# The order of the second gram product and the second projection on TensorE, and of the matching copy and square on ScalarE

**Profile.** How to read it: one execution, slowest core, us unless ns; L and a number is a source line. 1 busy time by engine, 2 the same in 40 slices (tenths; PEclk the granted TensorE clock), 3 DMA queues, 4 the chain that set the end, 5 groups by cost and what they waited for, 6 DMA issues and landing times.

```text
span 689.8 us, 10502 instructions
## 1 busy us (share of the span) xinstructions
PE 581.6 (84%) x3465; PEld 499.1 (72%) x3465; DVE 514.0 (75%) x1042; ACT 451.7 (65%) x1077; POOL 406.0 (59%) x421
## 2 busy tenths in 40 slices
PE   3868777978889986999889977999799949996888
PEld 3656666867778875887768866887788839885665
DVE  3699999798769996777779977888588967770341
ACT  0468878787687675777777766777777756763223
POOL 6777777777777777777777777777776100000000
PEclk9999999898999998999999998999999988998999
DMA  6122113111113212111122121111122110001000
GB/s 216 25 59 54 45 46 120 46 46 45 38 47 80 49 41 71 38 45 45 36 57 76 46 77 36 45 46 46 28 56 47 28 46 12 18 20 51 1 0 0
DMA packets 37699, 33.23 MB, mean 48 GB/s; under 512 B 20593, under 2 KB 29553, under 8 KB 37391
## 3 DMA queue, kind: packets, MB, share of 16 engines
q1 hardware_dynamic: 24335, 18.92, 9.5%
q0 software_dynamic: 13312, 13.66, 9.1%
HBM read 22.03 MB, written 0.01 MB: 32 GB/s over the span
## 4 chain that ended last, share of the span: by engine, by line
PE 59%; ACT 15%; DVE 12%; issue 11%; SPq 1%; DMA 1%; ACTq 0%; DVEq 0%
PE ps_b L565 17%; PE ps_z L490 12%; PE ps_y L480 6%; PE ps_u L469 5%; PE ps_t L454 5%; PE ps_y L481 4%; DVE var_y L940 3%; ACT upair L675 2%; ACT ysq L682 2%; ACT ushift L676 2%; PE ps_b L548 2%; PE ps_t L446 2%; DVE tvec L947 2%; PE ps_b L558 1%; ACT embt L664 1%
## 5 line engine op out<-in xcount | busy, mean ns | idle before, releaser
L394 POOL DMA_INDIRECT emb<-in_table,ids x416 | 404.8, 973 | 129.0 <-issue 125.2
L490 PE MATMUL ps_z<-tvec 128*128 128x136 f32 x1024 | 147.2, 289 | 4.5 <-DVE tvec L947 1.7
L490 PEld LDWEIGHTS ps_z<-tvec 128*128 128x128 f32 x1024 | 139.1, 198 | 13.0 <-issue 3.5
L940 DVE TENSOR_REDUCE var_y<-ysq 128x16 f32<-128x512 f32 x128 | 84.9, 682 | 43.0 <-ACT ysq L682 41.2
L480 PE MATMUL ps_y<-upair,wg_hi 128*128 128x512 f32 x128 | 62.5, 488 | 53.0 <-issue 47.2
L694 ACT ACTIVATE gram_now<-ps_z 128x512 f32<-128x512 f32 x128 | 76.0, 593 | 43.9 <-PE ps_z L490 40.2
L913 DVE TENSOR_TENSOR upair<-ps_u,upair 64x512 fp32r<-64x512 f32 x128 | 88.2, 689 | 11.0 <-ACT ushift L676 6.4
L947 DVE TENSOR_TENSOR tvec<-ps_y,rstd_y 128x512 f32<-128x512 f32 x128 | 88.5, 691 | 4.4
L682 ACT ACTIVATE ysq<-ps_y 128x512 f32<-128x512 f32 x128 | 73.3, 593 | 27.9 <-PE ps_y L481 27.9
L469 PE MATMUL ps_u<-mix,scaled 128*128 128x192 f32 (+4 forms) x512 | 84.9, 311 | 0.0
L675 ACT ACTIVATE upair<-ps_u 64x512 fp32r<-64x512 f32 x128 | 75.7, 591 | 10.6 <-PE ps_u L469 8.0
(11 more groups left out here) (159 smaller groups left out, 913.8 us busy)
## 6 DMA issues: line engine op xcount, KB each, us to landing
gram_all<-gram_now SPq DMA_DIRECT2D x256, 32.0 KB
emb<-in_table,ids POOLq DMA_INDIRECT x416, 2.4
dense<-in_dense SPq DMA_DIRECT2D x8, 512.0 KB, 3.8
extra_all<-extra_now SPq DMA_DIRECT2D x64, 32.0 KB
feat<-in_Wl SPq DMA_DIRECT2D x1, 1280.0 KB, 8.5
feat<-in_W SPq DMA_DIRECT2D x1, 1280.0 KB, 6.9
zn<-in_W SPq DMA_DIRECT2D x1, 512.0 KB, 9.4
ids<-in_ids SPq DMA_DIRECT2D x1, 208.0 KB, 2.4
```

The lines of the kernel that those rows point to most:

```text
L394: nc.gpsimd.indirect_dma_start(emb[it % 2][:, i, g, :], None, a["table"], bass.IndirectOffsetOnAxis(ap=ids[:, it, g, i:i + 1], axis=0),).t ...
L490: mm = pe.matmul(ps_z[:, t // 2, (t % 2) * TW:(t % 2 + 1) * TW], tv[:, 0:4 * PJ], tv, start=True, stop=True)
L940: V.tensor_reduce(var_y[:, g, :], ysq[:, g, :].rearrange("p (s q) -> p s q", q=PJ), AX.X, ALU.add).then_inc(d_vy, 1)
```

**Old kernel.**

| what | value |
|---|---|
| median of 3 runs | 690.48 us (689.91 to 691.49) |
| time of the profiled execution, and its span | 691.56 us, 689.8 us |
| mean granted clock of TensorE, share of full speed | 0.958 |
| PE (TensorE matmul) busy | 581.6 us, 84% |
| DVE (VectorE) busy | 514.0 us, 75% |
| ACT (ScalarE) busy | 451.7 us, 65% |
| POOL (GpSimd) busy | 406.0 us, 59% |
| chain that ended last | PE 59%, ACT 15%, DVE 12%, issue 11% |

**Task.**

```python
# e: (2048, 26, 64), 26 table rows gathered for each of 2048 samples
x = layer_norm(dense_t @ Wd.T, gd, bd)                            # (2048, 128)
y = layer_norm(jnp.einsum('bnd,ed->bne', e, Ws), gs, bs)          # (2048, 26, 128)
y = jnp.einsum('bne,pn->bep', y, Wsi)                             # (2048, 128, 32)
y = layer_norm(y, gsi, bsi)
T = jnp.concatenate([x[:, None, :], jnp.swapaxes(y, 1, 2)], axis=1)   # (2048, 33, 128)
Z = jnp.einsum('bnd,bmd->bnm', T, T)                              # gram matrix of each sample
z = layer_norm(Z[:, TRIL_I, TRIL_J] @ Wl.T, gl, bl)[:, :384]
h = jnp.maximum(jnp.concatenate([z, dense_t], axis=1) @ W_top1 + b_top1, 0.0)
h = jnp.maximum(h @ W_top2 + b_top2, 0.0)
return h @ W_top3                                                 # (2048, 1)
```

**Patch.** On TensorE the gram product of group 1 is issued ahead of the projection of group 1. On ScalarE the copy that empties `ps_z` after that product is issued ahead of the square of group 1. No instruction is added or removed.

```diff
                 if last is not None:
                     project(last, 0)
                 run_slot(stage, SLOTS, 2 * k + 1)
+                if older is not None:
+                    gram_y(older, 1)
                 if last is not None:
                     project(last, 1)
-                if older is not None:
-                    gram_y(older, 1)
...
                     run_slot(stage, slots, 2 * k + 1)
                     if last is not None:
                         square_y(last, 0)
+                    if older is not None:
+                        copy_gram(older, 1)
+                    if last is not None:
                         square_y(last, 1)
                         root_y(last, 0)
-                    if older is not None:
-                        copy_gram(older, 1)
                     if k < STEPS:
                         weights(k)
```

**Estimate beforehand.** Where the change acts, the order of two engines' queues was taken to set the time, with gathers limiting PE's gain. 30 waits x 0.25 us = 7.5 us; 690.5 - 7.5 = 683.0 us, range 677.0 to 688.8.

**After the run.** New time over old: 1.0134, so slower.

| kernel | median | lowest to highest | ratio to before, 95% interval |
|---|---|---|---|
| before | 690.19 us | 687.90 to 691.49, 4 runs | |
| after | 699.31 us | 696.05 to 701.97, 4 runs | 1.0134 [1.0083, 1.0184] |

What follows compares the result with a forecast made beforehand.

Steps and rivals of the forecast that it cites:

- The gap is filled: PE's idle time before the second projection: a 1.09 us gram product moves in and nearly fills it, adding no instruction.
- the step that it had picked: Short step from 330 us: the second projection starts at 331.48, after PE has idled 1.20 us.
- The size of the gain: PE's waits at L480: 30 of 44 before the second projection, 0.25 us net each, 7.5 us in all.
- The next `embt` copy comes sooner: On ACT: the gram copy moves ahead of the second square into a wait, so this copy comes sooner; no size given.
- In steps whose second slot is full PE doesn't idle, and the swap is neutral there: PE in full-second-slot steps: no idle time, so the swap neither gains nor loses.
- the late square: Second square follows PE's step end: both DVE normalizations start about 1 us later; the next first gram product may wait.
- a slower outcome: All 64 steps: delayed normalizations make PE wait 0.05 us more per step than it gains, about 693.5 us; chance 0.07.
- The expectation that the gathers would cap the gain of the early steps: POOL's early stretch: 117 gathers in 150 us, 1.28 us each without visible pause; PE can't outrun them by much.

**Why the prediction was wrong.**

In what follows, a step is one of the 64 steps of the kernel, counted from 0, and a full step is one whose second slot holds dense work.

**The gap is filled: right.** The prediction said that a gram product fits into PE's idle time ahead of the second projection. In the step that it had picked, this wait fell from 1.20 to 0.16 us, and over the span PE's wait at the projection fell from 47.2 to 16.3 us. Its estimate that 30 of the 44 waits stand ahead of the second projection was near: the trace has 33, with 43.4 us, and 12 with 5.2 us were left. The waits ahead of the first projection, which were to stay, grew from 3.8 to 11.1 us.

**The size of the gain, 30 waits at 0.25 us net, 7.5 us: near, but in part by luck.** With the new order only in the 18 steps whose second slot is empty, the kernel took 683.45 us against 689.52: 6.1 us faster, 0.34 us a step on average. But a filled gap was often no gain. In steps 2 to 12 the waits at the projection fell from 11.0 to 3.0 us in the changed kernel, while all of PE's idle time there stayed at 20.4 and 20.7 us and the steps took 93.5 and 92.6 us: PE waited for other things instead. And 7.2 us of the gain of the changed kernel came from three full steps, where none had been forecast.

**"The next `embt` copy comes sooner": wrong on average.** This is ScalarE's copy of the transposed rows, for which PE waits early in the step. It started 1.29 us after the opening of a step before and 1.36 us after. It came sooner only in some steps (1.67 us in place of 2.08 in most steps of `layer1`).

**"In steps whose second slot is full PE doesn't idle, and the swap is neutral there": this is the step that failed.** Both halves of it are wrong. In the trace of before PE idled ahead of the second projection in 16 full steps too, for 23.2 us, and three of these waits were the longest of all: 5.9, 5.6 and 6.9 us in steps 27, 43 and 59. These three steps gained 7.2 us by the change. The other 40 full steps lost 18.6 us. With the new order only in the full steps, the kernel took 702.66 us against 689.80, 12.9 us slower. Where PE had no gap to fill, the product merely pushed the second projection later by about 0.93 us, which is the time that eight of its pieces take in the chain of waits. The reasoning stopped at PE: PE's own work is the same in either order, but what other engines get from it, and when, is not.

**What is behind the late square: seen, and priced far too low.** The prediction said that the second square and both normalizations would start later, and gave a slower outcome a chance of 0.07, with 693.5 us as its worst (by its own 0.05 us in 64 steps it comes to 693.7). It followed only the normalizations to the next gram product. It missed the rest of VectorE's queue. VectorE takes its instructions in order, and behind the variance that waits for the second square stand the slot's own pieces, on which PE's next slot depends. In step 22, a full one, VectorE idled 0.69 us ahead of that variance while such a piece, `f_lo`, stood ready behind it. The piece started 2.73 us after its input was ready (2.09 before), PE idled 0.85 us for it, and the step grew from 8.17 to 9.20 us. That ScalarE and VectorE are strictly first in, first out is also what the Trainium skill says, in "TensorE: Matmul & The Clock Gate", section "Architectural detail: the array is 16× 32×32, not 1× 128×128". For VectorE the trace agrees, by those 0.69 us of idle time with ready work behind.

**The main cause, shown:** the new order makes the second square late, and VectorE's in-order queue, which holds the slot's work behind the variance that waits for it, passes the delay on. With that slot work moved ahead of the waiting variance and nothing else altered, the changed kernel fell from 699.31 to 683.70 us, 6.1 us below the kernel before. The same move in the old order gave 687.83 us. So the swap costs 9.1 us with VectorE's old queue and saves 4.1 us with the new one. Step 22 and its likes, 38 and 54, which had grown by a microsecond each, took 8.12 us again. What the swap still saves lies in the three full steps with the long waits, 7.2 us less than before; the steps with an empty second slot took 0.2 us less in sum.

**Which engine's half costs: mostly TensorE's.** TensorE's half alone took 699.35 us, as much as both. ScalarE's half alone took 761.39 us. Its copy, and the second square behind it, then wait for a product that PE issues behind the second projection, 138.8 us in all; in company the product is earlier, and the wait is 73.0 us (40.2 before). The halves aren't independent, and their costs can't be added. The copy between the squares does cost something in most steps of `layer1`, where ScalarE comes late from the slot's own work. The two squares around the opening of step 46, before (it opens at 439.42) and after (at 445.26), from the timelines:

```profile
439.38 1.08 ACT L682 ACTIVATE ysq<-ps_y 128x512 f32<-128x512 f32 x2
...
440.01 1.28 DVE L940 TENSOR_REDUCE var_y<-ysq 128x16 f32<-128x512 f32 x2 [1.76 <-ACT ysq L682]
```

```profile
445.22 0.60 ACT L682 ACTIVATE ysq<-ps_y 128x512 f32<-128x512 f32 x1
...
445.70 0.61 ACT L694 ACTIVATE gram_now<-ps_z 128x512 f32<-128x512 f32 x1
...
446.25 0.63 ACT L682 ACTIVATE ysq<-ps_y 128x512 f32<-128x512 f32 x1
...
446.92 0.69 DVE L941 TENSOR_REDUCE var_y<-ysq 128x16 f32<-128x512 f32 x1 [0.38 <-ACT ysq L682]
```

The two squares, back to back before, are parted by the copy, and step 46 takes 9.41 us instead of 8.95. With TensorE's half alone, where the squares stay together, it took 8.95, and with both halves and VectorE's move 9.03. Eight steps of `layer1` grew like this, by 0.44 to 0.48 us each.

**What stays open.** The expectation that the gathers would cap the gain of the early steps wasn't tested by itself, though the profiles speak for it: after the change PE waited for gathered rows once, 2.4 us at 120 us, and the chain of work that ended last runs through the gathers up to that point (12% of the span); before, neither is there. With the new order in the empty-slot steps alone it was 1.5 us at 120 us, and 12% again. Whether steps 2 to 12 gain anything is open too: three executions with the new order there on both engines took 92.6, 94.3 and 97.1 us for them, and the kernel before 93.5. How much of the 71.9 us of ScalarE's half alone is the late square and how much the lower granted clock (0.931 in its profiled execution) was not separated. How the 9.1 us divide between the two routes of the delay (the slot pieces that PE needs, and the normalizations up to the next projection) wasn't measured either: the move on VectorE relieves both.

**What to carry to other kernels.**

When two pieces of work on a busy engine trade places, its own sum of work says nothing; ask for each result that now comes later which in-order queue waits for it, and what stands behind that wait. Filling a gap helps at most in the steps that have one, and there too only where nothing else takes its place; read from the trace of before which steps have it, as the kind of step doesn't tell (three of the full steps had the longest waits here). Then make the order depend on the step (683.45 us here), or move ready work ahead of the instruction that will now wait (683.70 us). An order of one engine and the order of its consumers are one decision; tried one by one they gave 699.35 and 761.39 us.

**What the runs showed of the hardware that was not expected.**

The filled gap left PE's busy time larger, 586.5 us against 581.6, with the same 3,465 matmuls and no lower clock (0.966 against 0.958). The projection's first matmul (L480) rose from a mean of 488 to 503 ns and the gram pieces (L490) from 289 to 291. Part of it goes with waiting: in the changed kernel the first of eight gram pieces is recorded with 367 ns on average in the 20 cases where PE had been idle just before it, and with 309 in the other 108. For the first projection of a step it is the other way round, 476 ns behind idle time and 540 without, so these rows give no rule. A busy time that grew by 4.9 us didn't mean more work here; where exactly it comes from is not shown.
